# A gated cross-attention and recurrent-gate kernel: residual and division of the context on GpSimd, masks in row tiles, first norm's statistics 16 tiles ahead

### What does this kernel compute?

```python
# x: (4, 1024, 256), ctx: (4, 77, 256)
xn = layernorm(x)
q, k, v = heads(xn @ wq.T + bq), heads(ctx @ wk.T + bk), heads(ctx @ wv.T + bv)
s = q @ k.T / sqrt(16);  s[~mask] = min
s = keep only the 64 largest of 77, the others = min
x = x + tanh(g0) * ((softmax(s) @ v) @ wo.T + bo)
y = layernorm(x)
c = broadcast(in_c)
for xt in y:                      # 4 steps, one per batch, each 1024 x 256
    f, i = sigmoid(xt@wf.T + c@uf.T + bf), sigmoid(xt@wi.T + c@ui.T + bi)
    c = f * c + i * tanh(xt@wc.T + c@uc.T + bc)
x = x + tanh(g1) * tanh(y @ wo2.T + c @ uo.T + bo2)
```

### Which lines change?

VectorE loses the residual, the reciprocal and the division. ScalarE gets two copies out of PSUM: `attn` (attention output times tanh(g0)) and `ctxs` (context with its sums). GpSimd adds `attn` to the rows, takes the reciprocals of the sums as a power of -1 on 128x16, and multiplies; on its side the first norm's inverse deviation is taken for groups of 1, 1, 2, 4 and 8 tiles and from tile 16 on for single tiles, 16 tiles ahead, in four operations where there were three. VectorE takes the statistics of tiles 0 to 7 in slots -5 to -2, of tiles 8 to 15 in slot -1, and of tile t + 16 in slot t for t up to 15. The loads of x are issued without waiting for one another, on four semaphores, the first eight pairs ahead of the gates' weights. The masks' matmuls read 32 rows each, at rows 0, 32 and 64. The blocks of the keys lie in 10 columns of heads in place of 16, the score matmuls keep their sizes. On TensorE the q projection stands ahead of the transposes of the context, and the context's bank is free once ScalarE has copied it. Some operations change places within a slot.

```diff
+AHEAD = 16
+LN1_GROUPS = ((0, 1), (1, 2), (2, 4), (4, 8), (8, 16)) + tuple((s, s + 1) for s in range(16, T))
+BEFORE_STATS = 4
+KW = 10
+ROW_TILE = 32
...
@@ block.sync
             def load(i):
-                sp.dma_start(xres[:, bass.ds(2 * i, 2), :], ...).then_inc(x_in, 16)
+                at_least(sp, x_in[i % 4], 16 * (i // 4))
+                sp.dma_start(xres[:, 2 * i:2 * i + 2, :], ...).then_inc(x_in[i % 4], 16)
...
-            sp.wait_ge(x_in, 16)
-            load(1)
+            for i in range(2, 8):
+                load(i)
             sp.dma_start(wf, ...).then_inc(ffn_come, 16)
-            with sp.Fori(2, IT) as i:
-                hold(sp, held, x_in, 16 * i)
+            for i in range(8, IT):
                 load(i)
@@ block.gpsimd
+            def first_deviations(n, lo, hi):
+                pool.wait_ge(ln1_var, hi)
+                nc.gpsimd.tensor_scalar(ve1[:, lo:hi], mv1[:, lo:hi, 1], EPS, None, ALU.add).then_inc(ln1_eps, 1)
+                pool.wait_ge(ln1_eps, n + 1)
+                nc.gpsimd.tensor_tensor(rs1[:, lo:hi], ve1[:, lo:hi], minus_half[:].broadcast_to([P, hi - lo]),
+                                        ALU.pow).then_inc(rs1_in, 1)
+                pool.wait_ge(rs1_in, n + 1)
+                nc.gpsimd.tensor_tensor(nm1[:, lo:hi], mv1[:, lo:hi, 0], rs1[:, lo:hi], ALU.mult).then_inc(ln1_nm, 1)
+                pool.wait_ge(ln1_nm, n + 1)
+                nc.gpsimd.tensor_scalar(nm1[:, lo:hi], nm1[:, lo:hi], -1.0, None, ALU.mult).then_inc(rstd1, 1)
+
+            def divide(s, v):
+                cv = ctxs[:].rearrange("p (h d) -> p h d", d=DH + 1)
+                pool.wait_ge(ctxs_in, s + 1)
+                at_least(pool, ctxn_in, s)
+                nc.gpsimd.tensor_tensor(rden[:], cv[:, :, DH], minus_one[:].broadcast_to([P, H]), ALU.pow
+                                        ).then_inc(rden_in, 1)
+                at_least(pool, ctxT_ps, s - 1)
+                pool.wait_ge(rden_in, s + 1)
+                nc.gpsimd.tensor_tensor(ctxn[:, v]..., cv[:, :, 0:DH], rden[:]..., ALU.mult).then_inc(ctxn_in, 1)
+
+            def residual(s):
+                at_least(pool, biased, s + 1)
+                at_least(pool, attn_in, s + 1)
+                nc.gpsimd.tensor_tensor(xres[:, s], xres[:, s], attn[:], ALU.add).then_inc(x2_in, 1)
 ...
             def slot(i, u):
+                if there(t - 2):
+                    residual(t - 2)
                 [yTl of pair i - 2]
-                if there(t + 4):
-                    inverse_deviation(t + 4, mv1, ve1, rs1, nm1, ...)
                 if there(t - 2):
                     inverse_deviation(t - 2, mv2, ve2, rs2, nm2, ...)
+                for n, (lo, hi) in enumerate(LN1_GROUPS):
+                    if t == max(n - 4, lo - AHEAD + 1):
+                        first_deviations(n, lo, hi)
                 [new_state at u == 0; old_part_of now here at u == 1]
                 if there(t + 1):
                     [neg(t + 1) plus negmin]
+                if there(t - 1):
+                    divide(t - 1, 1 - u)
                 [bias of tile t + 3; state_low at u == 0]
@@ block.vector
             def slot(i, u):
                 [MAX8 of heads 0 to 11, tile t]
-                if there(t - 2):
-                    nc.vector.scalar_tensor_tensor(xres[s], o_ps[:, D:2 * D], tg[:, 0:1], xres[s], ALU.mult, ALU.add
-                                                   ).then_inc(x2_in, 1)
                 [MAX8 of heads 12 to 15]
+                if there(t):
+                    hold(dve, held, top1_in, t + 1)
+                    take_out(neg, top1, u, range(BEFORE_STATS))
                 [bn_stats of tile t - 2, after x2_in]
                 if there(t):
-                    take_out(neg, top1, u, range(H - FIRST_HEADS))
+                    take_out(neg, top1, u, range(BEFORE_STATS, BEFORE_STATS + 3))
                 [bn_aggr of tile t - 2]
                 [take_out of the other heads; negmin of tile t + 1]
+                if t == -1:
+                    for s in range(8, 16):
+                        spread(s)           # bn_stats of tile s, first norm
+                        variance(s)         # bn_aggr
                 [second MAX8]
-                nc.vector.reciprocal(rden[:], cv[:, :, DH]).then_inc(rden_in, 1)
-                [bn_stats of tile t + 5]
+                if AHEAD <= t + AHEAD < T:
+                    spread(t + AHEAD)
                 [memset of top2]
-                nc.vector.tensor_tensor(ctxn[:, v]..., cv[:, :, 0:DH], rden[:]..., ALU.mult).then_inc(ctxn_in, 1)
-                [bn_aggr of tile t + 5]
+                if AHEAD <= t + AHEAD < T:
+                    variance(t + AHEAD)
+                for s in {-5: (0,), -4: (1,), -3: (2, 3), -2: (4, 5, 6, 7)}.get(t, ()):
+                    spread(s)
+                    variance(s)
                 [second MATCH_REPLACE8]
@@ block.scalar
             def slot(i, u):
+                if there(t - 2):
+                    s = t - 2
+                    at_least(act, x2_in, s)
+                    at_least(act, attn_ps, s + 1)
+                    nc.scalar.activation(attn[:], o_ps[:, D:2 * D], ACT.Copy, scale=tg[:, 0:1]).then_inc(attn_in, 1)
                 ...
                 [xhat, yhat]
+                if there(t - 1):
+                    at_least(act, ctxn_in, s)
+                    at_least(act, ctx_ps, s + 1)
+                    nc.scalar.activation(ctxs[:], c_ps[:, 0:H * (DH + 1)], ACT.Copy).then_inc(ctxs_in, 1)
@@ block.tensor
             def masks(i, v):
                 for a in range(3):
-                    mm(s_ps[:, a, 0:n * NK], first_row[:],
-                       mbias[:, bass.ds((i + 1) // IB, 1), :].broadcast_to([P, n, NK]), start=True, stop=True)
+                    r = slice(ROW_TILE * a, ROW_TILE * (a + 1))
+                    mm(s_ps[:, a, 0:n * NK], first_row[r],
+                       mbias[r, bass.ds((i + 1) // IB, 1), :].broadcast_to([ROW_TILE, n, NK]), start=True, stop=True)
 ...
-                        gate(k, 0, (0,))
+                        first_gate_high(k)      # the products with the high part of y
                 [transposes of the kept scores, chunks 4 to 9]
+                if u == 0 and there(k, IT):
+                    first_gate_low(k)           # waits for yTl, then the products with the low part
                 if there(t - 1):
-                    at_least(pe, ctxn_in, s)
+                    at_least(pe, ctxs_in, s)
                     [context of tile t - 1 into c_ps]
                 [gate 0 second half, or gate 2]
-                [transposes of ctxn into o_ps, after x2_in and ctxn_in]
                 [at u == 0: q of the next pair into c_ps]
+                [transposes of ctxn into o_ps, after attn_in and ctxn_in]
```

More of the change, by code:

```diff
@@ L111, with ln1_group @@
 FIRST, LAST = -3, IT + 1
+LN1_GROUPS = ((0, 1), (1, 2), (2, 4), (4, 8), (8, 16)) + tuple((s, s + 1) for s in range(16, T))
+AHEAD = 16
+def ln1_group(s):
+    return next(n for n, (lo, hi) in enumerate(LN1_GROUPS) if lo <= s < hi)
 BEGIN, END = IT + 1, IT + 1
@@ L165, in build @@
         rden = sb("rden", [P, H])
+        ctxs = sb("ctxs", [P, H * (DH + 1)])
+        minus_one = sb("minus_one", [P, 1])
         ctxn = sb("ctxn", [P, 2, D])
@@ L181, in build @@
         o += HC
+        kmask = stage[:, o:o + KW]
+        o += KW
         ctx_in = stage[:, o:o + KD * B * NK].rearrange("p (k n) -> p k n", k=KD)
@@ L203, in build @@
         w_in, ctx_come, wqo_come, ffn_come = sem("w_in"), sem("ctx_come"), sem("wqo_come"), sem("ffn_come")
-        x_in, held = sem("x_in"), sem("held")
+        x_in, held = [sem(f"x_in{n}") for n in range(4)], sem("held")
+        ln1_nm = sem("ln1_nm")
         row_set = sem("row_set")
@@ L292, in _ @@
             nc.gpsimd.memset(minus_half[:], -0.5).then_inc(pool_set, 1)
+            nc.gpsimd.memset(minus_one[:], -1.0).then_inc(row_set, 1)
             nc.gpsimd.memset(first_row[:], 0.0).then_inc(row_set, 1)
-            pool.wait_ge(row_set, 1)
-            nc.gpsimd.memset(first_row[0:1], 1.0).then_inc(row_set, 1)
+            pool.wait_ge(row_set, 2)
+            for a in range(3):
+                nc.gpsimd.memset(first_row[ROW_TILE * a:ROW_TILE * a + 1], 1.0).then_inc(row_set, 1)
+            pool.wait_ge(row_set, 5)
             pool.wait_ge(pool_set, 4)
@@ L327, in inverse_deviation @@
                 nc.gpsimd.tensor_scalar(nm[:], mv[:, 0:1], rs[:], -1.0, ALU.mult, ALU.mult).then_inc(rstd, 1)
+            def first_deviations(n, lo, hi):
[16 more added lines that the diff above has]
+                pool.wait_ge(rden_in, s + 1)
+                nc.gpsimd.tensor_tensor(ctxn[:, v].rearrange("p (h d) -> p h d", d=DH), cv[:, :, 0:DH],
+                                        rden[:].rearrange("p (h o) -> p h o", o=1).broadcast_to([P, H, DH]),
+                                        ALU.mult).then_inc(ctxn_in, 1)
+            def residual(s):
+                at_least(pool, biased, s + 1)
```

(63 more changed lines are left out.)

89 lines of the change are left out of this document (34 added, 55 removed).

### Where does the old version spend its time?

How to read it: one execution, slowest core, us unless ns; L and a number is a source line. 1 busy time by engine, 2 the same in 40 slices (tenths; PEclk the granted TensorE clock), 3 DMA queues, 4 the chain that set the end, 5 groups by cost and what they waited for, 6 DMA issues and landing times.

```text
span 527.6 us, 12044 instructions
## 1 busy us (share of the span) xinstructions
PE 450.5 (85%) x3260; PEld 396.8 (75%) x3260; DVE 496.0 (94%) x3429; ACT 288.1 (55%) x575; POOL 317.3 (60%) x411
## 2 busy tenths in 40 slices
PE   5776679998989898989899998989898989789960
PEld 3545457887878797979797887878797979688960
DVE  2699999999999999999999999999999999996777
ACT  2345446565656656465656565656656465536552
POOL 4693954474857566574747474857566564625744
PEclk9985788999999999999999999999999999979995
DMA  8532100000000000000000000000000000000224
GB/s 240 163 95 80 41 1 1 2 2 2 1 1 2 2 1 2 1 2 1 2 2 2 1 2 2 2 2 1 2 2 2 1 2 2 1 2 1 81 80 159
DMA packets 12865, 13.04 MB, mean 25 GB/s; under 512 B 1152, under 2 KB 12672, under 8 KB 12800
## 3 DMA queue, kind: packets, MB, share of 16 engines
q1 hardware_dynamic: 12800, 12.29, 7.5%
HBM read 8.10 MB, written 4.19 MB: 23 GB/s over the span
## 4 chain that ended last, share of the span: by engine, by line
DVE 83%; PE 7%; DMA 3%; issue 3%; SPq 1%; ACT 1%; POOL 0%; DVEq 0%; ACTq 0%
DVE top L487 26%; DVE kept L493 20%; DVE neg L493 20%; DVE negmin L533 8%; DMA xres<-x_dram 3%; PE s_ps L893 2%; PE g_ps L893 2%; DVE xres L509 2%; DVE st L519 2%; DVE xres L601 2%; DVE rden L549 1%; PE c_ps L1009 1%; DVE mv L570 1%; SPq L268 1%; PE pt_ps L862 1%
## 5 line engine op out<-in xcount | busy, mean ns | idle before, releaser
L487 DVE MAX8 top<-neg 128x8 f32<-128x77 f32 x1024 | 151.4, 219 | 0.0
L346 POOL TENSOR_TENSOR neg<-neg,negmin 128x1232 f32<-128x1232 f32 x32 | 72.0, 2251 | 64.4 <-DVE negmin L533 64.4
L493 DVE MATCH_REPLACE8 neg<-top,neg 128x77 f32<-128x77 f32 x512 | 107.1, 219 | 0.0
L493 DVE MATCH_REPLACE8 kept<-top,neg 128x77 f32<-128x77 f32 x512 | 106.7, 219 | 0.0
L1009 PE MATMUL c_ps<-vbd,probT 128*128 128x51 f32 (+2 forms) x640 | 76.4, 277 | 0.1
L1009 PEld LDWEIGHTS c_ps<-vbd,probT 128*128 128x128 f32 (+1 forms) x640 | 76.1, 196 | 0.2 <-ACT probT L648 0.2
L322 POOL TENSOR_SCALAR ve<-mv 128x1 f32<-128x1 f32 x64 | 17.4, 271 | 87.9 <-DVE mv L525 77.2
L648 ACT ACTIVATE probT<-pt_ps,escale 128x512 f32<-128x512 f32 x64 | 44.6, 699 | 42.7 <-PE pt_ps L862 42.7
L862 PE MATMUL pt_ps<-ident,kept 128*128 128x128 f32 x320 | 48.5, 284 | 14.0 <-issue 7.0
L698 ACT ACTIVATE kept<-kept 128x1232 f32<-128x1232 f32 x32 | 39.4, 1230 | 30.6 <-DVE kept L493 30.4
L941 PE MATMUL s_ps<-kbd,qT 64*128 64x154 f32 (+2 forms) x320 | 55.0, 399 | 0.0
(11 more groups left out here) (164 smaller groups left out, 1178.6 us busy)
## 6 DMA issues: line engine op xcount, KB each, us to landing
xres<-x_dram SPq DMA_DIRECT2D x16, 256.0 KB, 2.7
out_dram<-xres SPq DMA_DIRECT2D x16, 256.0 KB, 2.2
hpre<-w_ffn_dram SPq DMA_DIRECT2D x1, 2048.0 KB, 8.8
hpre<-w_attn_dram SPq DMA_DIRECT2D x1, 512.0 KB, 4.2
brow<-brows_dram SPq DMA_DIRECT2D x1, 384.0 KB, 4.2
hpre<-ctxT_dram SPq DMA_DIRECT2D x1, 308.0 KB, 3.1
wa<-w_attn_dram SPq DMA_DIRECT2D x1, 256.0 KB, 3.8
wa<-w_attn_dram SPq DMA_DIRECT2D x8, 32.0 KB, 2.6
```

The lines of the kernel that those rows point to most:

```text
L346: nc.gpsimd.tensor_tensor(neg[:, v], neg[:, v], negmin[:, v].rearrange("p (h o) -> p h o", o=1) .broadcast_to([P, H, NK]), ALU.add).then_i ...
L487: done = nc.vector.max(top[:, h], neg[:, u, h])
L493: done = nc.vector.match_replace(dst[:, u, h], top[:, h], neg[:, u, h], -BIG)
```

### What were the times without the change?

| What | Value |
|---|---|
| time, median of 3 runs (lowest to highest) | 530.36 us (529.24 to 531.59) |
| profiled execution: its own time / its span | 529.28 us / 527.6 us |
| busy, whole span: PE, DVE, ACT, POOL | 450.5, 496.0, 288.1, 317.3 us |
| chain of waits: share of DVE / PE / DMA | 83% / 7% / 3% |
| start of the second MATCH_REPLACE8 of three tiles in a row (chain of waits, L493 `kept`) | 220.51, 234.63, 248.74 us |
| first MAX8 of the first tile (timeline) | 27.77 us |
| POOL L352, sum of two 128x256 tiles, x32 | 23.5 us, mean 734 ns |
| POOL L346, scores less their minimum, 128x1232, x32 | 72.0 us, mean 2251 ns |
| POOL L322 / L327, additions and products of 128x1 for both norms, x64 each | mean 271 / 285 ns |
| PE, three mask matmuls of one tile, then the first score matmul (timeline) | start 266.00, then 266.53 us |
| PE o_ps L1026 (transposes of the context) waiting for DVE ctxn L565 | 32.6 us in 17 times |

### Faster or slower?

Slower: a run takes 24.7% more time than it did.

The changed kernel takes 661.0 us (660.28 to 662.47) against 530.33 us: ratio 1.2471, 95% interval 1.2446 to 1.2496. The profiled span is 658.5 us.

What follows compares the result with a forecast made beforehand. The prediction took VectorE as the mid-kernel bound, with TensorE a close second after the change. From 530 us it took 24 for work off VectorE and 1 for the start, added 3 for waits: 508 us, range 497 to 526.

Steps and rivals of the forecast that it cites:

- The work taken off VectorE: VectorE, every tile: residual 0.38, reciprocal 0.16, division 0.29 us saved, about 0.1 lost to reordering; 0.75 us times 32, 24 us.
- small waits there, costing 3 us in all: Context's way through ScalarE's copy and GpSimd's division behind the 2.25 us shift: TensorE's 2 to 3 us of work nearly covers it.
- busy, but under the period: GpSimd, each tile: gains a sum and a product of 0.73 us each and a power, loses 1.1 us of first norm.
- The rival to the forecast: GpSimd's 128x16 power: if paid per column, 5 us a tile, TensorE waits some 3, near 560 us; chance of slower 0.15.
- VectorE would otherwise wait: Start: eight tiles' first-norm statistics fill VectorE's waiting time in one burst and leave the last 16 slots; 1 us gained.
- The masks: TensorE, each tile: 0.53 us may lose two thirds, bringing TensorE to 25.3 us a pair against VectorE's 26.7.

### Why was the prediction wrong?

The forecast was 508 us; the kernel took 661.0 us against 530.33. The main cause: GpSimd's division, above all a 2.92 us power on 128x16, was put on a way on which TensorE, ScalarE, VectorE and GpSimd wait for one another in order, so that its length is added to every tile instead of being hidden. With the power cut to one column the kernel took 567.7 us (93 less); with the reciprocal on VectorE, the product ahead of the shift of the scores and a burst of statistics moved, 527.2 us.

- **The work taken off VectorE** was forecast at 0.83 us a tile for residual, reciprocal and division, less 0.1 us for worse hiding. The parts that were isolated hold: the residual alone is worth 0.40 us a tile (13.86 against 14.26 us; read: 0.38), the rest of the change, its reordering above all, costs 0.14. VectorE's total fell from 496.0 to 480.6 us. But VectorE was idle for a quarter of mid-kernel, so none of it reached the end. In the fastest kernel, with the order mended and only the reciprocal left on VectorE, a tile takes 13.48 us on average against 14.11 before: 0.63 us of the 0.75. This term of the forecast was about right in size; what hid it was the wait.

- **The step that failed: "small waits there, costing 3 us in all" for the longer way of the context.** It asked whether ScalarE's copy and GpSimd's power and product (the power without a price) fit into the 2 to 3 us of other work that TensorE has meanwhile. In the pair shown, the way from the copy's start to the product's end takes 4.2 us in one tile and 8.1 us in the other (311.94 to 316.11, 328.13 to 336.18). In 18 of 32 tiles the division did not start when the context was copied: it stood in GpSimd's queue behind norms, gates and the shift, of which the forecast had counted the shift alone; the shift waits for VectorE in 10 tiles. In the other 14 the copy itself came late, and GpSimd waited for it (26.0 us). What comes after the division on TensorE, the projection and the next tile's scores, waits for it too, and VectorE's next minimum waits for those scores. The pair shown took 37.4 us (35.6 on average) in place of 28.2. TensorE waited for the division in all 32 tiles, 103.0 us. Only moving the division ahead of the shift brought 624.2 us, 37 less, with the power unchanged. Only moving the residual and the second norm's statistics later brought nothing (671.9 us, 11 more): by the waits the way is also closed through TensorE's own queue, where the scores stand behind the projection. Only putting the residual back on VectorE brought 5.7 us (655.3 us).

- **GpSimd's load was not the cause.** The forecast had it "busy, but under the period", and that held: 137.56 of 200 us is some 26 us of a 37.4 us pair (17.7 before), still under the 28.2 us of a pair before. Yet one term of it was wrong, the 1.1 us a tile that GpSimd was to lose of the first norm: in the pair shown it still takes four operations for each tile, 1.4 us (306.24 to 307.67).

- **The rival to the forecast named the power** and priced it at 5 us a tile and the kernel at 560 us. The price was too high (2.92 us; the step per column is 0.16 us, not 0.3) and the consequence too small: it counted some 3 us of TensorE's wait for each context, and not that the other engines' work waits behind it in turn. That a power of 2.92 us did more harm than one of 5 us was to do is the ring, not the price.

- **TensorE's clock was left out.** TensorE's idle stretches of 2 and 5 us in a pair brought its granted clock to 0.88 in mid-kernel, from 1.00. Three stretches of the changed kernel show the order of events (busy time by stretch: stretch, its us, then busy us of TensorE's matmuls, its weight loads, VectorE, ScalarE and GpSimd, granted clock, DMA):

```profile
323.40:331.20 7.80, 7.80 (x62) 7.21 (x59) 6.94 (x49) 5.67 (x13) 6.88 (x12) 1.00 0.01 3
331.30:336.20 4.90, 0.00 (x0) 0.00 (x0) 3.67 (x27) 0.00 (x0) 4.76 (x4) 0.83 0.00 0
336.20:341.00 4.80, 4.14 (x12) 2.52 (x13) 0.00 (x0) 2.42 (x5) 2.58 (x3) 0.50 0.00 0
```

  TensorE is full at 1.00 (2.4 GHz), then waits with nothing to do, and comes back at 0.50 (1.2 GHz) just for the projection that everybody waits for: its four matmuls take 2.07 us in place of 1.03, as this line of the kernel before has it:

```profile
278.28 1.03 PE L1053 MATMUL o_ps<-wa,ctxnT 128*128 128x256 f32 x4
```

  With matmuls added in those waits, and nothing else changed, the granted clock was 1.00 and the kernel took 627.1 us, 34 less; the lower clock cost at least about that much.

- **The start was forecast as free** ("VectorE would otherwise wait"). The statistics of eight tiles stood after its wait and not in it, and delayed the first MAX8 from 27.77 to 33.82 us; moved into the wait they gave back 4.6 us (532.4 to 527.8 us). And the first residual on GpSimd stood behind 9.84 us of weight conversion, for which VectorE waited 7.8 us once; with six of its eight parts moved into GpSimd's idle time, in the kernel with the other mends, the time fell from 524.3 to 517.5 us, and of a wait of 8.12 us 0.80 was left.

- **The masks** were right in direction: from a tile's first mask matmul to the matmul behind the three it is 0.30 us at full clock (316.59 to 316.89) in place of 0.53, where two thirds less (0.18 us) was forecast; in the pair's other tile, at half the clock, it is 0.49 (339.95 to 340.44). No run tests the masks alone.

These shares overlap (a shorter power also lifts the clock) and do not add up to 131 us. What was not tried: the power on 16 columns together with a deeper pipeline, in which TensorE would transpose a context one tile later.

Of the forecast gain of 22 us, 13 us were reached: with the reciprocal on VectorE, product and residual on GpSimd, and order, burst, statistics and weights mended, the kernel takes 517.5 us. Step by step: with division and residual both on VectorE the rest of the change alone took 539.2 us; the residual on GpSimd made it 532.4, the burst in the wait 527.8, the second norm's statistics in their old place 525.9, the product on GpSimd 524.3 (not clear of noise), the weights in the idle time 517.5. So of the moved work only the residual's gain is clear, 6.8 us; the other steps undo what the change itself had cost. The 0.63 us gained in each tile would be 20 us in 32; 1.4 us of it go before tile 4 and 3.8 us behind tile 31, and what makes the end longer stays open.

### What carries over to other kernels?

When work moves to an engine with idle time, price the instruction at its full shape from a row, then walk its queue: what stands ahead of it there, what that waits for, and who waits for it behind. If that walk comes back to where it began within one tile, the length can be added to the tile although the engine has idle time, as here; a share of busy time (69% in mid-kernel) does not show it. Mend the order before the placement, and look at the first tile by itself, where one-time work stands in the same queue.

### What did the runs show of the hardware that was not expected?

A product on VectorE with both operands in SBUF waited for GpSimd's instruction: it took 0.42 to 1.62 us, mean 1.04. One that began inside GpSimd's 2.25 us shift ended 0.28 us behind it (308.88 against 308.60); the next began inside a 0.74 us sum and ended 0.27 us behind that (322.94 against 322.67). With one operand in PSUM the product took 0.40 us, and the kernel 532.4 us in place of 553.9. VectorE's MAX8 was not held up so: 16 of them beside the next shift (from 319.71) took 2.33 us, as they did elsewhere. The Trainium skill, "SBUF — State Buffer", section "SBUF: two separate sides", says that VectorE and GpSimd share a port pair as an exclusive lock, which a VectorE instruction with two SBUF inputs needs against a GpSimd instruction that reads SBUF, and that the loser waits for the whole instruction. The trace here agrees: 1.61 us for the product that began 0.92 us into the shift.

A power on GpSimd grew by 0.16 us for each column of 128 rows: 0.57, 0.72, 1.05, 1.66 and 2.92 us for 1, 2, 4, 8 and 16 columns. One power of a single column took 2.30 us (12.96 to 15.26 in the changed kernel), beside copies on VectorE (13.12 to 15.23); what held it was not tested.
